# Deformable convolution: running sums of the interpolation in PSUM, taps handled in pairs

**Trace summary.** The page is one execution under the profiler, slowest core; times in us unless marked ns, Lnnn a source line. Parts: engine busy times, 40 slices in busy tenths (PEclk is TensorE's granted clock), DMA queues, the critical chain, the costliest instruction groups (busy, mean ns, idle before and its releaser), DMA issues. The chain is left out here.

```text
span 2994.6 us, 59375 instructions
## 1 busy us (share of the span) xinstructions
PE 2596.4 (87%) x23458; PEld 1426.4 (48%) x23458; DVE 2228.8 (74%) x2747; ACT 1695.0 (57%) x2727; POOL 390.8 (13%) x332
## 2 busy tenths in 40 slices
PE   6994999889999999999999687847777789878978
PEld 2441343445545555555666353423333454566565
DVE  6878889678988898898888522277777733776786
ACT  3001101189999999999999104044444432587663
POOL 0000000000000000000000001078888820000000
PEclk9996999989999999999999888959999999878857
DMA  4230321230110101011010204598898830000002
GB/s 159 76 132 36 125 109 46 73 116 4 42 42 7 39 7 42 4 42 42 7 39 7 82 2 132 146 367 305 317 339 315 332 120 1 5 2 2 2 2 113
DMA packets 98610, 282.91 MB, mean 94 GB/s; under 512 B 12172, under 2 KB 44428, under 8 KB 94452
## 3 DMA queue, kind: packets, MB, share of 16 engines
q0 software_dynamic: 42112, 152.08, 13.8%
q1 hardware_dynamic: 43036, 106.25, 11.8%
q10 hardware_dynamic: 13216, 20.97, 2.0%
HBM read 231.92 MB, written 47.34 MB: 93 GB/s over the span
## 5 line engine op out<-in xcount | busy, mean ns | idle before, releaser
L978 ACT ACTIVATE att_exp<-att_scores,att_affine_now 128x1368 f32<-128x1368 f32 x771 | 1034.5, 1402 | 13.6 <-PE att_scores L909 12.4
L909 PE MATMUL att_scores<-att_q_stack,att_k_stack 128*32 128x456 f16 x9276 | 816.0, 359 | 26.7 <-DMA att_k_stack<-unit_parts 17.7
L943 PE MATMUL att_pv<-att_exp,att_v_stack 128*32 128x456 f32 x4608 | 772.3, 548 | 0.8 <-issue 0.8
L1040 DVE TENSOR_TENSOR att_exp_sum<-att_exp_sum,att_exp 128x1368 f32<-128x1368 f32 x384 | 607.9, 1583 | 20.3 <-ACT att_exp L978 2.6
L923 PE MATMUL att_pv<-att_exp_sum,att_pick 128*32 128x456 f32 x1158 | 539.5, 548 | 0.0
L909 PEld LDWEIGHTS att_scores<-att_q_stack,att_k_stack 128*32 128x32 f16 x9276 | 345.7, 96 | 398.3 <-ACT att_exp L978 217.4
L1743 DVE SCALAR_TENSOR_TENSOR dcn_val<-dcn_gathered,corners_weight,dcn_val 128x256 f32<-128x256 f32 x864 | 348.7, 477 | 105.8 <-ACT dcn_val L1702 105.7
L397 PE MATMUL conv_pm<-conv_points,conv_w_points 128*128 128x504 f32 (+2 forms) x928 | 404.3, 596 | 23.9 <-DVE conv_spare L693 18.2
L1683 POOL DMA_INDIRECT dcn_gathered<-corner_table,corners_index x288 | 371.6, 1290 | 213.6 <-SPq L1676 126.1
L1036 DVE TENSOR_TENSOR att_exp_sum<-att_exp 128x1368 f32<-128x1368 f32 x192 | 303.9, 1583 | 112.6 <-ACT att_exp L978 112.6
L397 PEld LDWEIGHTS conv_pm<-conv_points,conv_w_points 128*128 128x128 f32 x928 | 177.7, 193 | 252.7 <-issue 224.8
(11 more groups left out here) (252 smaller groups left out, 2634.9 us busy)
## 6 DMA issues: line engine op xcount, KB each, us to landing
corner_table<-off_x_turned SPq DMA_DIRECT2D x64, 256.0 KB, 3.8
conv_w_even<-in_w_v SPq DMA_DIRECT2D x12, 960.0 KB, 5.0
att_q_stack<-unit_parts SPq DMA_DIRECT2D x36, 256.0 KB, 6.1
att_k_stack<-unit_parts SPq DMA_DIRECT2D x36, 256.0 KB, 7.0
unit_parts<-conv_stage ACTq DMA_DIRECT2D x8, 1024.0 KB, 4.0
conv_w_odd<-in_w_v SPq DMA_DIRECT2D x12, 640.0 KB, 6.2
conv_w_even<-in_w_k SPq DMA_DIRECT2D x12, 384.0 KB, 3.1
att_v_stack<-v_turned SPq DMA_DIRECT2D x9, 512.0 KB, 9.3
```

The source lines that it names most:

```text
L909: mm = pe.matmul(sc[k:k + HD, mt % 2, c, 0:QC], ks[:, s, mt * P + k:mt * P + k + HD], qs[:, s, BEGIN[nb] + c * QC:BEGIN[nb] + (c + 1) * QC ...
L943: mm = pe.matmul(pv[c * HD:(c + 1) * HD, slot, 0:QC], vs[s][:, mt, :], e[:, mt % R, c, :], start=mt == 0, stop=mt == MT - 1)
L978: act.activation(e[:, mt % R, :, :], sc[:, mt % 2, :, 0:QC], ACT.Exp, scale=rate, bias=cur[:, slot, 1:2]).then_inc(exped, 1)
L1040: dve.tensor_tensor(t, t, e[:, at + k, :, :], ALU.add).then_inc(added, 1)
```

**Old kernel.**

| | before |
|---|---|
| time, median of 3 runs (lowest to highest) | 3020.03 us (3003.56 to 3026.3) |
| the profiled execution: its time, its span | 2996.41 us, 2994.6 us |
| gathers (indirect DMA): number, start of the first and of the last issue | 288, 1946.1 us and 2404.3 us |
| interpolation steps on Vector: number, start of the first and of the last | 864, 1954.7 us and 2420.3 us |
| moved by the gathers' queue in the whole kernel | 152.08 MB |

**Task.**

```python
v1 = gather(pad_x, y1i, x1i)
v2 = gather(pad_x, y1i, x2i)
v3 = gather(pad_x, y2i, x1i)
v4 = gather(pad_x, y2i, x2i)
...
value = (hh * hw * v1 + hh * lw * v2 + lh * hw * v3 + lh * lw * v4) * mask[..., None]
value = jnp.transpose(value, (0, 1, 2, 4, 3)).reshape(N, oH, oW, C * kk)
w = jnp.transpose(dcn_weight, (1, 2, 3, 0)).reshape(C * kk, -1)
return jnp.einsum('nhwc,cf->nhwf', value, w)
```

**Change tried.** The running sum of the interpolation gets PSUM tiles of its own, `ps_v`, two banks of two tile-taps each. Scalar writes the first product there, and Vector's second and third term are added in place; the fourth term reads the sum from PSUM and writes the result into `val` in SBUF. Tile-taps are handled in pairs throughout: Scalar makes two first products and then moves the turned pair of two pairs back, with one instruction of 512 elements where both taps belong to one tile and two of 256 elsewhere; TensorE turns a pair with four transposes into one bank and then does two products. `ps_t` has two banks in place of three tiles of a bank each. Scalar waits for the last steps of the pair two back before it writes a bank again (it waited for the turn six tile-taps back before). The number of instructions on Vector, their sizes, the gathers and the products are unchanged.

```diff
--- before
+++ after
@@ -1649,12 +1644,14 @@
         GS = 15
         BATCH = 3
         VS = 6
-        TS = 3
-        BEHIND = 3
+        BANKS = 2
+        BEHIND = 2
+        PAIRS_IN_GROUP = GT * TAPS // 2
         g = n.sb("gathered", [P, GS, 4 * C])
         val = n.sb("val", [P, VS, C])
         vt = n.sb("val_turned", [P, 2, TAPS, CB, GT * P])
-        ps_t = n.ps("ps_t", [P, TS, 2 * CB, P])
+        ps_v = n.ps("ps_v", [P, BANKS, 2, C])
+        ps_t = n.ps("ps_t", [P, BANKS, 2, CB, P])
         ps_o = n.ps("ps_o", [P, 2, CB, CH])
         got = [n.sem(f"gathered{i}") for i in range(GS // BATCH)]
         first = n.sem("first_product")
@@ -1663,15 +1660,11 @@
         kept = n.sem("turned_moved")
         product = n.sem("product")
         added = n.sem("added")
-        def groups(body):
-            for gr in range(NGR):
-                body(gr, gr % 2)
-        def interpolated(count):
-            return 3 * count + (2 if count % 2 else 0)
+        STEPS = 6
+        def wait_gathered(eng, m):
+            eng.wait_ge(got[m % GS // BATCH], (m // GS + 1) * BATCH * 16)
 
         with nc.Block() as block:
 
@@ -1679,46 +1672,42 @@
             def _(pool):
                 for m in range(TILES * TAPS):
                     if m % BATCH == 0 and m >= GS:
-                        pool.wait_ge(step, interpolated(m - GS + BATCH))
+                        pool.wait_ge(step, STEPS * ((m - GS + BATCH + 1) // 2))
                     pool.indirect_dma_start(g[:, m % GS, :], None, table_dram,
                                             bass.IndirectOffsetOnAxis(ap=IDX[:, m:m + 1], axis=0)).then_inc(
                                                 got[m % GS // BATCH], 16)
 
-            def wait_gathered(eng, m):
-                eng.wait_ge(got[m % GS // BATCH], (m // GS + 1) * BATCH * 16)
             @block.scalar
             def _(act):
-                def pair(t2, gt, gslot):
-                    for u in range(2):
-                        for k in range(TAPS):
-                            i = u * TAPS + k
-                            m = t2 * (2 * TAPS) + i
-                            wait_gathered(act, m)
-                            if m >= VS:
-                                act.wait_ge(turned, m - (VS - 1))
-                            act.activation(val[:, i % VS, :], g[:, m % GS, 0:C], ACT.Identity,
-                                           scale=CW[:, m:m + 1, 0]).then_inc(first, 1)
-                            if i >= BEHIND:
-                                move(t2, i - BEHIND, gt, gslot)
-                    for i in range(2 * TAPS - BEHIND, 2 * TAPS):
-                        move(t2, i, gt, gslot)
-                def move(t2, i, gt, gslot):
-                    u, k = divmod(i, TAPS)
-                    act.wait_ge(turned, t2 * (2 * TAPS) + (i + 1))
-                    at = (gt + u) * P
-                    act.activation(vt[:, gslot, k, :, at:at + P], ps_t[:, i % TS, 0:CB, :], ACT.Identity).then_inc(kept, 1)
-                def group(gr, slot):
-                    if gr >= 2:
+                def first_products(p):
+                    if p >= BANKS:
+                        act.wait_ge(step, STEPS * (p - BANKS + 1))
+                    for h in range(2):
+                        m = 2 * p + h
+                        wait_gathered(act, m)
+                        act.activation(ps_v[:, p % BANKS, h, :], g[:, m % GS, 0:C], ACT.Identity,
+                                       scale=CW[:, m:m + 1, 0]).then_inc(first, 1)
+                def move(p):
+                    gr, at = divmod(2 * p, GT * TAPS)
+                    (gt, k), (gt2, k2) = divmod(at, TAPS), divmod(at + 1, TAPS)
+                    if at == 0 and gr >= 2:
                         act.wait_ge(product, gr - 1)
-                    for h in range(GT // 2):
-                        pair(gr * (GT // 2) + h, 2 * h, slot)
-                groups(group)
+                    act.wait_ge(turned, p + 1)
+                    if gt == gt2:
+                        act.activation(vt[:, gr % 2, k:k + 2, :, gt * P:(gt + 1) * P], ps_t[:, p % BANKS, :, :, :],
+                                       ACT.Identity).then_inc(kept, 1)
+                    else:
+                        act.activation(vt[:, gr % 2, k, :, gt * P:(gt + 1) * P], ps_t[:, p % BANKS, 0, :, :], ACT.Identity)
+                        act.activation(vt[:, gr % 2, k2, :, gt2 * P:(gt2 + 1) * P], ps_t[:, p % BANKS, 1, :, :],
+                                       ACT.Identity).then_inc(kept, 1)
+                for p in range(NGR * PAIRS_IN_GROUP):
+                    first_products(p)
+                    if p >= BEHIND:
+                        move(p - BEHIND)
+                for p in range(NGR * PAIRS_IN_GROUP - BEHIND, NGR * PAIRS_IN_GROUP):
+                    move(p)
 
             @block.vector
             def _(dve):
@@ -1728,38 +1717,37 @@
                     dve.wait_ge(added, CB * (c + 1))
                     gn.chunk_stats(dve, X, b, c)
 
-                def pair(t2):
-                    for i in range(0, 2 * TAPS, 2):
-                        if waiting and i % 4 == 2 and waiting[0][1] + 2 <= t2 // (GT // 2) >= NGR - 2:
-                            stats(*waiting.pop(0))
-                        m = t2 * (2 * TAPS) + i
-                        for q in range(1, 4):
-                            for k in range(2):
-                                if q == 1:
-                                    dve.wait_ge(first, m + (k + 1))
-                                else:
-                                    dve.wait_ge(step, m * 3 + (2 * q - 3 + k))
-                                v = val[:, (i + k) % VS, :]
-                                dve.scalar_tensor_tensor(out=v, in0=g[:, (m + k) % GS, q * C:(q + 1) * C],
-                                                         scalar=CW[:, m + k:m + k + 1, q], in1=v,
-                                                         op0=ALU.mult, op1=ALU.add).then_inc(step, 1)
-                def add(gr, slot):
+                def interpolate(p):
+                    for q in range(1, 4):
+                        for h in range(2):
+                            m = 2 * p + h
+                            if q == 1:
+                                dve.wait_ge(first, 2 * p + 2)
+                            else:
+                                dve.wait_ge(step, p * STEPS + 2 * q - 3 + h)
+                            if q == 3 and m >= VS and h == 0:
+                                dve.wait_ge(turned, p + 1 - VS // 2)
+                            v = ps_v[:, p % BANKS, h, :]
+                            dve.scalar_tensor_tensor(out=val[:, m % VS, :] if q == 3 else v,
+                                                     in0=g[:, m % GS, q * C:(q + 1) * C], scalar=CW[:, m:m + 1, q], in1=v,
+                                                     op0=ALU.mult, op1=ALU.add).then_inc(step, 1)
+                def add(gr):
                     for ob in range(CB):
                         dve.wait_ge(product, gr + 1)
                         xs = X[:, ob, gr * CH:(gr + 1) * CH]
-                        dve.tensor_tensor(xs, ps_o[:, slot, ob, :], xs, ALU.add).then_inc(added, 1)
-                def group(gr, slot):
-                    for h in range(GT // 2):
-                        t2 = gr * (GT // 2) + h
-                        pair(t2)
+                        dve.tensor_tensor(xs, ps_o[:, gr % 2, ob, :], xs, ALU.add).then_inc(added, 1)
+                for gr in range(NGR):
+                    for at in range(PAIRS_IN_GROUP):
+                        if waiting and gr >= NGR - 2 and at % 2 == 1 and waiting[0][1] + 2 <= gr:
+                            stats(*waiting.pop(0))
+                        interpolate(gr * PAIRS_IN_GROUP + at)
                     if gr:
-                        add(gr - 1, 1 - slot)
-                groups(group)
+                        add(gr - 1)
                 for b, c in waiting + [(b, NCH - 2) for b in range(CB)]:
                     stats(b, c)
-                add(NGR - 1, 1)
+                add(NGR - 1)
                 for b in range(CB):
                     stats(b, NCH - 1)
                 gn.channel_moments(dve)
@@ -1767,54 +1755,54 @@
 
             @block.tensor
             def _(pe):
-                def turn(gr, gt, k):
-                    i = (gt % 2) * TAPS + k
-                    m = gr * (GT * TAPS) + (gt * TAPS + k)
-                    pe.wait_ge(step, interpolated(m + 1))
-                    if m >= TS:
-                        pe.wait_ge(kept, m - (TS - 1))
-                    for b in range(CB):
-                        mm = pe.transpose(ps_t[:, i % TS, b, :], val[:, i % VS, b * P:(b + 1) * P], ident[:, :])
+                def turn(p):
+                    pe.wait_ge(step, STEPS * (p + 1))
+                    if p >= BANKS:
+                        pe.wait_ge(kept, p + 1 - BANKS)
+                    for h in range(2):
```

(36 more changed lines are left out.)

**Outcome.** The changed kernel takes 2929.25 us (median of 4 runs, 2928.5 to 2929.95); the kernel before took 3011.8 us beside it (median of 4 runs, 2997.02 to 3026.3).

A forecast was written before the change was run, and what follows sets the result against it. Gathers set the pace, their issues delayed by Vector's SBUF reads; once freed, the transfer would bound. Of at most 51 us, 35 us was taken: 3020 - 35 = 2985 us, with 2960 to 3025 in eight cases of ten.

The forecast's parts named there:

- GpSimd and Vector hinder each other while Vector reads two SBUF operands: Interpolation stage: this makes GpSimd's gather issues 1.29 us in the mean against 1.04 us undisturbed; the change removes one operand.
- An issue with its gap goes to 1.35 us: Gather issues on GpSimd: if Vector's SBUF operand is what delays them, issue plus gap goes to about 1.35 us.
- The transfer becomes the limit at 371 GB/s, 407 us for the stage, so at most 51 us are to be had: Gathers: 151 MB at 371 GB/s is 407 us, against 458 us between first and last issue before the change.
- TensorE and the last group keep some of it: TensorE, busy 39 of 50 us, and the last group's trailing products keep part of 51 us; 35 us was taken off.
- A step through PSUM may cost more, with room for 0.1 us: Vector's 864 steps: a PSUM operand may lengthen each, and Vector has room for about 0.1 us on each.
- Pairs and fewer slots ahead cost little: Handling in pairs: added work lies off the path; Scalar runs four taps ahead, not six, and slots free slightly later.
- the way to a slower kernel that I feared: Dependent Vector steps through two PSUM banks take 0.17 us more each; Vector about 495 us, kernel near 3055 us; slower: 0.10.

**Why the prediction missed the time and had the cause.**

The main cause of the 2.7% is that the interpolation steps no longer read two operands from SBUF. Each of 864 Vector steps read the gathered row and the running sum there, and beside trains of such steps (steps that follow one another without a pause) GpSimd's issue of a gather was held up: mostly by less than one step, but 24 times until the whole train had ended. The issue fell from 1290 to 939 ns in the mean, the longest from 10.78 to 1.04 us, and the stretch of the 288 issues from 458.2 to 376.7 us. With this one operand of the kernel before read from a PSUM bank of zeros, which leaves the sum itself out, and nothing else changed, the kernel took 2941.9 us against 3013.5 us. With the pairs kept and the sums back in SBUF it took 3011.2 us, ratio 0.9992 (0.9969 to 1.0015) to the kernel before.

- *GpSimd and Vector hinder each other while Vector reads two SBUF operands.* Right in one direction, and shown: bringing back only the SBUF reads of two steps in three, with all intermediate results still in PSUM (the interpolation is then incomplete), made the issue 1164 ns in the mean and the kernel 2969.9 us. That Vector is hindered hardly shows: its step took 477 ns in the mean with two SBUF operands and 482 and 474 ns with one, and only single steps were longer, up to 531 ns against 491 ns. The row behind this step was also misread, since it gave only the end of a train: the long issue of 5.63 us began at 2198.92 us not just ahead of a train of ten steps but 4.8 us into one of 24:

```profile
2194.15 9.59 DVE L1743 SCALAR_TENSOR_TENSOR dcn_val<-dcn_gathered,corners_weight,dcn_val 128x256 f32<-128x256 f32 x24 [0.52 <-ACT dcn_val L1702]
```

  The Trainium skill ("SBUF — State Buffer", section "SBUF: two separate sides") says that a Vector operation with two SBUF inputs and a GpSimd operation that reads SBUF take a shared pair of ports as an exclusive lock: whichever starts first has it for the whole instruction, and the other one blocks. The traces agree for most issues, which read their indices from SBUF: 143 of the 167 that began well inside a train of such steps were late by less than one step. They go beyond it for the others: one issue lasted 10.78 us, through 26 steps in a row. The lock itself is not seen in a trace.
- *An issue with its gap goes to 1.35 us.* Slightly high: it is 0.94 us and 0.30 us. I had taken the undisturbed issue from one that lasted 1.04 us; the median before was already 944 ns.
- *The transfer becomes the limit at 371 GB/s, 407 us for the stage, so at most 51 us are to be had.* This is the step that failed: the cap of 51 us, where the stretch of the issues gave 81.5 us. The 371 GB/s came from the first 50 us, taken as free of the disturbance since Vector was short of work. It was not free: it held the ramp at the start and a long issue too. Between 1960 and 1970 us, inside that stretch, the kernel before moved 411 GB/s, and between 1970 and 1980 us, with an issue of 2.86 us in it, 345 GB/s. Those rows were there to be read; they follow here.

```profile
1950.00:1955.00 5.00, 0.00 (x0) 0.00 (x0) 0.30 (x1) 0.84 (x3) 3.78 (x5) 0.50 0.96 325
...
1960.00:1970.00 10.00, 4.46 (x16) 2.44 (x16) 9.30 (x25) 5.31 (x15) 7.82 (x8) 0.50 1.03 411
1970.00:1980.00 10.00, 4.41 (x16) 2.45 (x16) 8.81 (x23) 5.18 (x14) 8.17 (x7) 0.50 0.94 345
```

  Columns as in the other stretches: busy time and instructions of PE, PEld, Vector, Scalar and GpSimd, the clock, the DMA share, GB/s. At 411 GB/s the 151 MB of the gathers take 367 us, which leaves up to 91 us to gain; the changed kernel moved 409 GB/s between 2100 and 2150 us and gained 81.5 us on the stretch. A DMA share of 0.99 was read as a full queue, but at 0.99 it moved 371 and at 1.02 to 1.03 it moved 399 to 409. Whether the transfer is the limit now stays open, so 411 GB/s is no proven ceiling: 288 issues of 0.94 us with gaps of 0.30 us take 357 us by themselves, GpSimd stood about 20 us longer for slots (my estimate from 43.0 us in 76 waits), and the two add up to the 376.7 us.
- *TensorE and the last group keep some of it.* Right: from the last issue to the next stage it now takes 52.1 us instead of 40.2 us, so 11.9 us went back, and the later stages took 3.9 us more, unexplained. I had taken 16 us off the cap for this; the sum of 15.8 us is close to it in part by luck, since the 3.9 us were not meant. The cap was what was wrong. The forecast also started from 3020 us where the kernel before measured 3011.8 us, which makes 8 us of the miss.
- *A step through PSUM may cost more, with room for 0.1 us.* It costs nothing to speak of: 482 and 474 ns against 477 ns. So the way to a slower kernel that I feared, 0.17 us more per step and 3055 us, did not come. The Trainium skill ("VectorE: DVE Perf Modes", section "The TRN2 errata — SBUF-src ops pay a fixed extra latency per instruction") gives a fixed part of 120 cycles for a PSUM source and 58 for SBUF. By that a step would have been about 65 ns longer (my estimate from the page's 0.96 GHz). The trace disagrees for this operation, which has one of its two sources in PSUM, and the measurement decides.
- *Pairs and fewer slots ahead cost little.* Right: with the pairs and the sums in SBUF the ratio was 0.9992.

One part stays open. With only the operand moved, tile-tap by tile-tap, the kernel took 2941.9 us and GpSimd waited 65.3 us for slots, against 2929.25 us and 43.0 us in the changed kernel. The intervals of the ratios, 0.9761 (0.9718 to 0.9804) and 0.9726 (0.9672 to 0.9780), overlap, but the runs do not: the fastest of the one took 2935.7 us, the slowest of the other 2930.0 us. So about 13 us more come with the pairs or with the results in PSUM once the issue is free; which of the two was not tried by itself.

**What to carry to other kernels.**

Where GpSimd issues DMAs beside a busy Vector, compare the mean of the issue with its median: a mean far above it, with single issues that end just after a train of Vector steps does, says that the gathers wait for Vector and not for memory. Here moving one of two SBUF operands of those steps to PSUM freed the issue at no price per step, and trains of only two such steps with others between them lost little (383.3 us for the issues against 376.7 us). For the ceiling of a transfer take the best short stretch without a long issue, which is a lower bound, and not an average that may hold the disturbance itself. And let a timeline start well ahead of the row in question: a train at the edge of the view is shown shorter than it is.

**What the runs showed of the hardware.**

- Beside Vector steps with two SBUF operands that follow one another, most gather issues of GpSimd are late by less than one step (143 of 167 took at most 1.28 us), but some are not let in until the train has ended: one hung 10.78 us through 26 steps, and in that time the DMA engines fell to 101 GB/s. Issues over 1.3 us ended 0.8 us after a train's last step in 24 of 27 cases in the kernel before, and in all 29, 46 and 18 cases in the three kernels that put such steps back. Beside steps with one operand in PSUM no issue took more than 1.04 us (288 issues each in two kernels).
- The kernel before scattered over 29 us (2997.0 to 3026.3), and the kernel with pairs and sums in SBUF over 23 us (2999.7 to 3022.9, 10 runs), while the changed kernel stayed within 1.5 us in 4 runs. The scatter shrank with the long issues, but that they are its cause is not shown: the kernel before with its one operand moved had no long issue and still scattered over 11 us (2935.7 to 2946.4, 4 runs).
- Scalar's first product costs 473 ns into PSUM and 499 ns into SBUF (medians).
